# Stage semaphores taken from two standing sets that ScalarE resets, instead of a fresh set preset and cleared by SyncE around every stage

## The chip, the cores and the metric

The kernel runs on one core of a Trainium2 chip, in one launch. The metric is device time in microseconds. In this document PE is TensorE's matmul, PEld its weight load, DVE is VectorE, ACT is ScalarE, POOL is GpSimd and SP is SyncE; a trailing q (SPq, ACTq) is the engine's own instruction queue, where semaphore and branch instructions and DMA issues are shown.

## The reference

A network of four blocks works on one image tensor `x` of (4, 56, 56, 64). Each block adds a convolution-like mixer and then a feed-forward part to the residual:

```python
x = x + neighbourhood_attention(_ln_c(x), ...)      # 7x7 windows, 8 heads, low-rank q and k
t = t + lstm(_ln_t(t), ...)                         # over the 3136 tokens of an image
x = x + sign_conv(_ln_c(x), ...)                    # 3x3, weights and inputs as signs
t = t + gated_experts(_ln_t(t), ...)                # top 2 of 8, silu(h1)*h3
x = x + shifted_window_attention(_ln_c(x), ...)
t = t + sample_experts(_ln_t(t), ...)               # top 2 of 8 for a whole image, then a norm
x = x + dynamic_conv(_ln_c(x), ...)                 # four kernels mixed per image
t = t + gelu_experts(_ln_t(t), ...)                 # top 2 of 8
```

The order of the parts is fixed: each reads the sum that the part before it leaves. The change leaves all of this arithmetic as it is.

## The kernel before, in words

The residual lies in SBUF as `X` for the whole run, with a transposed, normed copy in `xT`. Each part of the network is one or more stages: a norm (`norm_stage`, `norm_rows_stage`), a projection, the mixer itself, an addition back (`add_back_stage`), a router, an expert loop, and so on. Within a stage the code of each engine is written by hand, in a block with one function per engine, and engines wait for each other by semaphores alone. A block ends with a meeting of all engines: each drains and adds to a counter, POOL waits for the full count and then lets all go on. So no stage begins before the one ahead has ended on every engine.

`Stage` (L112) hands out a `Tools` object, whose `sems` (L92) allocates semaphores by name. Every wait in the kernel is written against `ONE` plus a count, so a semaphore has to stand at 1 when a stage begins. Before the change `sems` opens a block of its own in which SP adds 1 to each new semaphore (L100), which ends with a meeting (L96). When the stage is over, `Stage` opens another block in which SP clears each of them (L124), with a meeting too (L120). A stage thus has three meetings: after the presets, after the work, after the clears. The stage `lstm` calls `sems` four times (L381, in a loop at L503, L544), and `sign_add` and `dyn_add` stand inside the stages `sign_conv` and `dyn`, whose semaphores are cleared together with theirs.

Names that the steps below touch: `na_qkv`, `na` and `na_out` are the neighbourhood attention; `lstm`, `lstm_add`; `sign_conv`, `sign_add`; `gated_router`, `gated_seat`, `gated`, `gated_out` are the gated experts; `win`, `win_add`; `sample_ffn`, `sample_out`; `dyn`, `dyn_add`; `gelu_router`, `gelu_split`, `gelu`; `final` (L2956) stores the result. A norm begins on DVE at L158. `gated_router` writes filler rows by a DMA that its end does not wait for (L1405); POOL waits for it in `gated_seat` ahead of its scatter (L1526). The engine code stays word for word the same; its lines in the changed file are 20 higher.

Of the kernel before, what the change touches and what calls it, by code (L numbers as in the profile page):

```python
# [34 lines left out]
class Count:  # L35
# [6 lines left out]
    def __init__(self, eng, sem):  # L42
        self.eng, self.sem, self.total, self.base, self.n = eng, sem, 0, 0, 0
        self.pending = None
# [32 lines left out]
ONE = 1  # L77


class Tools:  # L80


    def __init__(self, env, name, stack):
        self.nc, self.name, self.stack, self.blocks, self.taken = env.nc, name, stack, ExitStack(), []

    def sb(self, n, shape, dt=F32):
        return self.stack.enter_context(self.nc.sbuf_tensor(f"{self.name}_{n}", shape, dt))
# [3 lines left out]

    def sems(self, names, suffix=""):  # L92

        s = {n: self.stack.enter_context(self.nc.semaphore(f"{self.name}_{n}{suffix}")) for n in names.split()}
        self.taken += s.values()
        with self.nc.Block() as block:  # L96
            @block.sync
            def _(sp):
                for sem in s.values():
                    sp.sem_inc(sem, ONE)  # L100
        return s

    def block(self):
        return self.nc.Block()
# [6 lines left out]
@contextmanager  # L111
def Stage(env, name):  # L112

    with ExitStack() as stack:
        st = Tools(env, name, stack)
        yield st
        st.blocks.close()
        if st.taken:

            with env.nc.Block() as block:  # L120
                @block.sync
                def _(sp):
                    for sem in st.taken:
                        sp.sem_clear(sem)  # L124


def norm_stage(env, name, eps, xT, renorm=False, std2_all=None, steps=None):

    nc = env.nc
    with Stage(env, name) as st:
        s = st.sems("centered squared variance root normed transposed copied chain variance2 root2")
        G2 = 2 * CG
# [99 lines left out]
def norm_rows_stage(env, name, eps, xT, rows, blank, sorted_rows, renorm=False, std2_all=None):  # L234

    nc = env.nc
    with Stage(env, name) as st:
        s = st.sems("centered squared variance root normed transposed copied high lowered chain variance2 root2 blanked")  # L240
        G2 = 2 * CG
# [96 lines left out]
def add_back_stage(env, name, yT):  # L338

    nc = env.nc  # L340
    with Stage(env, name) as st:
        s = st.sems("transposed added")
        psT = [st.ps(f"psT{k}", [P, 1024]) for k in range(2)]
        block = st.open_block()

        @block.tensor
        def _(pe):
            for i in range(NCH):
                if i > 1:

                    pe.wait_ge(s["added"], ONE + i - 1)
                for g in range(CG):
                    c0 = i * CCOL + g * P
                    last = nc.tensor.transpose(psT[i % 2][:, g * P:(g + 1) * P], yT[:, c0:c0 + P], env.ident[:, :])
                last.then_inc(s["transposed"], 1)

        @block.vector
        def _(dve):
            for i in range(NCH):
                dve.wait_ge(s["transposed"], ONE + i + 1)  # L360
                x = env.X[:, i * 2 * CG:(i + 1) * 2 * CG, :]
                nc.vector.tensor_tensor(x, psT[i % 2][:, 0:CCOL].rearrange("p (g c) -> p g c", c=C), x, ALU.add).then_inc(s["added"], 1)
# [2568 lines left out]
def setup_stage(env):  # L2931

    nc = env.nc
    with Stage(env, "setup") as st:
        s = st.sems("loaded cleared made")
        block = st.open_block()

        @block.sync
        def _(sp):
            x = env.d["x"].rearrange("b h w c -> (b h w) c").rearrange("(a g p) c -> a p g c", a=2, p=P)  # L2940
            Xv = env.X[:, :, :].rearrange("p (g a) c -> p a g c", a=2)
            for a in range(2):
                sp.dma_start(Xv[:, a], x[a]).then_inc(s["loaded"], 16)
            sp.wait_ge(s["loaded"], ONE + 32)

        @block.gpsimd
        def _(pool):
            nc.gpsimd.memset(env.ones[:, :], 1.0).then_inc(s["made"], 1)
            nc.gpsimd.memset(env.ident[:, :], 0.0).then_inc(s["cleared"], 1)
            pool.wait_ge(s["cleared"], ONE + 1)  # L2950
            nc.gpsimd.affine_select(out=env.ident[:, :], in_=env.ident[:, :], compare_op=ALU.not_equal, fill=1.0,
                                    base=0, pattern=[[-1, P]], channel_multiplier=1).then_inc(s["made"], 1)
            pool.wait_ge(s["made"], ONE + 2)


def store_stage(env, out):  # L2956
    nc = env.nc
    with Stage(env, "final") as st:
        s = st.sems("stored")
        block = st.open_block()  # L2960

        @block.sync
        def _(sp):
            o = out.rearrange("b h w c -> (b h w) c").rearrange("(a g p) c -> a p g c", a=2, p=P)
            Xv = env.X[:, :, :].rearrange("p (g a) c -> p a g c", a=2)
            for a in range(2):
                sp.dma_start(o[a], Xv[:, a]).then_inc(s["stored"], 16)
            sp.wait_ge(s["stored"], ONE + 32)

        @block.gpsimd  # L2970
        def _(pool):
            for sem in [env.seated, env.blanked, env.spared] + env.put:
                pool.sem_clear(sem)

def program(nc, d, out, stages=None):
    env = Env()
    env.nc, env.d = nc, d
    with ExitStack() as ctx:
        env.ctx = ctx
        env.X = ctx.enter_context(nc.sbuf_tensor("X", [P, 2 * NG, C], F32))  # L2980
        env.ident = ctx.enter_context(nc.sbuf_tensor("ident", [P, P], F32))
        env.ones = ctx.enter_context(nc.sbuf_tensor("ones", [P, P], F32))
        env.xT = ctx.enter_context(nc.sbuf_tensor("xT", [P, HALF], F32))
        env.seated = ctx.enter_context(nc.semaphore("seated"))
        env.blanked = ctx.enter_context(nc.semaphore("blanked"))
        env.spared = ctx.enter_context(nc.semaphore("spared"))
        env.put = [ctx.enter_context(nc.semaphore(f"put{b}")) for b in range(2)]
        setup_stage(env)
        for name in stages or STAGES:
            STAGES[name](env)  # L2990
        store_stage(env, out)


def lstm_layer(env):
# [105 lines left out]
```

## Time and profile before

| | |
|---|---|
| median of 3 runs | 4008.72 us (4005.91 to 4012.25) |
| the profiled execution | 4015.16 us |
| its span, first to last instruction | 4013.4 us |
| granted TensorE clock over the span | 0.843 |
| semaphores preset and cleared by SP | 324 each |
| blocks for presets, blocks for clears | 33, 30 |

The profiled execution is 6.44 us longer than the median of the runs; 1.8 us of it lie outside the span. Rows give times from the span's start. Semaphore instructions and meetings are not counted as busy time on the page, so they have to be looked for by their lines.

### The profile page before, as it was taken

To read this page: it belongs to the slowest core of one execution; us is meant where nothing else is said; L and a number is where in the kernel's file an instruction comes from. 1 tells how busy PE (TensorE), PEld (TensorE's weight loads), DVE (VectorE), ACT (ScalarE), POOL (GpSimd) and SP (SyncE) were. 2 spreads that over 40 slices of the span, in tenths; PEclk is the share of its full clock that TensorE was granted. 3 is DMA by queue.
4 is the path that set the end of the run, shared out by engine and by line. 5 is a ranking of instruction groups with operands and counts; after the bars stand their busy time and mean duration, and the time that the engine had idled before them with its cause. 6 is when DMAs were issued, how large, how long until landed. Compare 5 with 4: busy or idle time off the path is not lost. (4 is left out here: it accounts for less than half of the span.)

```text
span 4013.4 us, 52965 instructions
## 1 busy us (share of the span) xinstructions
PE 2787.5 (69%) x16925; PEld 1455.4 (36%) x16926; DVE 2342.5 (58%) x2776; ACT 1334.7 (33%) x1818; POOL 573.3 (14%) x767
## 2 busy tenths in 40 slices
PE   3299999999937644000999992789846385498997
PEld 2145454454426523000333330566622344222222
DVE  4698888888644645400666665577763714455554
ACT  2311111111024322000555552455633201377775
POOL 0000000000000002776455552100000100000000
PEclk9599999999969975555999996799968696699998
DMA  4600000000020009301000002000000000100001
GB/s 79 131 3 2 5 5 2 5 5 3 5 38 0 0 15 71 77 26 40 24 28 28 29 27 73 12 0 0 0 8 0 14 0 1 27 0 0 0 0 32
DMA packets 157660, 81.66 MB, mean 20 GB/s; under 512 B 126242, under 2 KB 147284, under 8 KB 156436
## 3 DMA queue, kind: packets, MB, share of 16 engines
q1 hardware_dynamic: 144148, 66.79, 8.8%
q0 software_dynamic: 13440, 13.99, 1.1%
q8 instruction: 35, 0.57, 0.1%
q14 instruction: 37, 0.30, 0.0%
HBM read 45.90 MB, written 34.84 MB: 20 GB/s over the span
## 5 line engine op out<-in xcount | busy, mean ns | idle before, releaser
L887 PE MATMUL na_psO<-xT,ident 128*128 128x448 f32 x1470 | 611.8, 573 | 63.9 <-DVE xT L697 63.9
L1899 DVE SCALAR_TENSOR_TENSOR gated_hid<-gated_psL,gated_undo,gated_sl 128x512 f32<-128x512 f32 x280 | 209.9, 750 | 413.1 <-ACT gated_sl L1857 407.4
L887 PEld LDWEIGHTS na_psO<-xT,ident 128*128 128x128 f32 x1470 | 294.8, 203 | 358.8 <-issue 267.2
L2926 DVE TENSOR_TENSOR gelu_hid<-gelu_gate,gelu_act 128x896 f32<-128x896 f32 x224 | 244.0, 1092 | 224.3 <-PE gelu_psY L2836 120.9
L693 DVE TENSOR_TENSOR xT<-na_sc,na_v 128x2800 f32<-128x2800 f32 x105 | 322.5, 3071 | 49.5 <-PE na_psO L887 39.6
L2894 ACT ACTIVATE gelu_act<-gelu_psU,gelu_b,gelu_undo 128x896 f32<-128x896 f32 x224 | 245.1, 1097 | 105.1 <-PE gelu_psU L2853 104.9
L1857 ACT ACTIVATE gated_sl<-gated_psU,gated_undo 128x512 f32<-128x512 f32 x280 | 192.4, 687 | 238.3 <-PE gated_psL L1781 238.3
L1731 POOL DMA_INDIRECT gated_y_rows<-gated_yr,gated_to x224 | 215.7, 963 | 214.8 <-DVE gated_yr L1889 161.7
L815 ACT ACTIVATE na_sc<-na_psS 128x392 f32<-128x392 f32 x105 | 52.1, 497 | 579.8 <-PE na_psS L875 579.8
L1781 PE MATMUL gated_psU<-gated_xs,gated_w 128*128 128x512 f16 x672 | 203.7, 385 | 34.1 <-DVE gated_hid L1899 33.3
L1529 POOL DMA_INDIRECT gated_sorted_x<-gated_in_rows,gated_in_seat x196 | 209.2, 1067 | 117.4 <-issue 62.2
L2853 PE MATMUL gelu_psU<-gelu_xs,gelu_w 128*128 128x448 f16 x896 | 218.9, 371 | 0.9 <-ACT gelu_act L2894 0.9
L2836 PE MATMUL gelu_psY<-gelu_hid,gelu_w 128*64 128x448 f32 x896 | 216.3, 564 | 4.6 <-DVE gelu_hid L2926 4.6
L1769 PE MATMUL gated_psX<-gated_ident,gated_xr 128*128 128x128 f16 x224 | 21.9, 221 | 244.6 <-DMA gated_xr<-gated_sorted_x 244.6
L1794 PE MATMUL gated_psY<-gated_hid,gated_wd 128*64 128x512 f32 x672 | 180.9, 617 | 0.0
L693 DVE TENSOR_TENSOR na_prod<-na_q,na_k 128x1400 f32 (+1 forms) x105 | 169.5, 1615 | 3.7 <-DVE na_pair L723 1.6
L1781 PE MATMUL gated_psL<-gated_xs,gated_w 128*128 128x512 f16 x560 | 168.1, 382 | 0.0
L875 PE MATMUL na_psS<-na_pair,ident 128*128 128x392 f32 x420 | 158.8, 501 | 0.0
L1015 POOL MEMSET na_out_w<- 128x128 f32 x1 | 0.2, 205 | 1050.3 <-POOLq L96 1050.3
L2853 PEld LDWEIGHTS gelu_psU<-gelu_xs,gelu_w 128*128 128x128 f16 x896 | 74.3, 102 | 198.9 <-issue 82.8
L1841 ACT ACTIVATE gated_xs<-gated_psX 128x512 f16<-128x512 f16 x56 | 32.9, 588 | 315.3 <-PE gated_psX L1769 315.3
L1781 PEld LDWEIGHTS gated_psU<-gated_xs,gated_w 128*128 x672 | 49.7, 97 | 199.1 <-issue 198.1
(505 smaller groups left out, 4746.4 us busy)
## 6 DMA issues: line engine op xcount, KB each, us to landing
gated_sorted_x<-gated_in_blank SPq DMA_DIRECT2D x1, 7392.0 KB, 25.0
gated_xr<-gated_sorted_x SPq DMA_DIRECT2D x56, 132.0 KB, 2.1
gated_out_y<-gated_y_rows SPq DMA_DIRECT2D x14, 448.0 KB, 4.7
gated_y_rows<-gated_yr,gated_to POOLq DMA_INDIRECT x224, 2.1
na_rows_o<-na_turned SPq DMA_DIRECT2D x60, 56.0 KB
na_rows_v<-na_qkv_rows SPq DMA_DIRECT2D x14, 224.0 KB, 3.2
xT<-na_rows_v SPq DMA_DIRECT2D x8, 392.0 KB, 15.5
gated_sorted_x<-gated_in_rows,gated_in_seat POOLq DMA_INDIRECT x196, 2.2
```

The source lines that it names most:

```text
L693: nc.vector.tensor_tensor(main, near(slice(E, E + MID), [P, K, n, MID]), slide(far[:, row, :, :]), ALU.mult).then_inc(sem, 1)
L887: last = nc.tensor.matmul(psO[parity][:, 0:HD * W], env.ident[:, :], ring[b][:, l].rearrange("p c j -> p (c j)"), start=(kr == 0 and l == ...
L1529: nc.gpsimd.indirect_dma_start(out=sorted_rows[:, :], out_offset=bass.IndirectOffsetOnAxis(ap=seat[k][:, t:t + 1], axis=0), in_=rows[k][:, ...
L1731: nc.gpsimd.indirect_dma_start(out=y_rows[:, :], out_offset=bass.IndirectOffsetOnAxis(ap=to[k][:, q:q + 1], axis=0), in_=yr[k][:, q, :], i ...
L1781: last = nc.tensor.matmul(ps[:, :], w13[p][:, bass.ds(e, 1), c0:c0 + P].rearrange("p a n -> p (a n)"), xs[k][:, :], start=(p == 0), stop=( ...
L1794: last = nc.tensor.matmul(psY[k][(j % 2) * C:(j % 2 + 1) * C, :], wd[k][:, j * C:(j + 1) * C], hid[k][j][:, :], start=(r == 0), stop=(r == 2))
L1857: nc.scalar.activation(sl[j % 2][:, :], psU[j % 2][:, :], ACT.Silu, scale=undo1[:, :]).then_inc(s["silu"], 1)
L1899: nc.vector.scalar_tensor_tensor(hid[k][j][:, :], psL[j % 2][:, :], undo3[:, :], sl[j % 2][:, :], ALU.mult, ALU.mult).then_inc(s["prod"], 1)
L2836: last = nc.tensor.matmul(psY[h * C:(h + 1) * C, 0:TC], w2[:, e, j, :], hid[k % 2][:, h, :], start=False, stop=(k % NS == NS - 1))
L2853: last = nc.tensor.matmul(psU[k % 2][:, bank(h)], w1[p][:, e, j * HT:(j + 1) * HT], xs[h][:, cols(t)], start=(p == 0), stop=(p == 1))
L2894: nc.scalar.activation(act_out[k % 2][:, :, :], both(psU[k % 2]), ACT.Gelu, bias=b1[:, e, j:j + 1], scale=undo[:, :]).then_inc(s["gelu"], 1)
L2926: nc.vector.tensor_tensor(hid[k % 2][:, :, :], gate[(t * NE + e) % 2][:, :, :], act_out[k % 2][:, :, :], ALU.mult).then_inc(s["prod"], 1)
```

## The change

A program has two sets of 30 semaphores, made once. At the start of the kernel `first_sets` presets all 60 on SP, in a block; at its end `last_sets` clears all 60 in a block. A stage that asks for semaphores takes the set whose turn it is, by position. At its first call `sems` flips the turn and issues, on ACT and outside any block, a clear and an increment for every semaphore that the stage before used of the other set. Further calls within a stage take the next places of the same set and issue nothing. The blocks for presets and clears of each stage are gone.

```diff
     def sems(self, names, suffix=""):
 
-        s = {n: self.stack.enter_context(self.nc.semaphore(f"{self.name}_{n}{suffix}")) for n in names.split()}
-        self.taken += s.values()
-        with self.nc.Block() as block:
-            @block.sync
-            def _(sp):
-                for sem in s.values():
-                    sp.sem_inc(sem, ONE)
-        return s
+        env = self.env
+        if not self.taken:
+
+            env.turn = 1 - env.turn
+            for sem in env.sets[1 - env.turn][0:env.used[1 - env.turn]]:
+                self.nc.scalar.sem_clear(sem)
+                self.nc.scalar.sem_inc(sem, ONE)
+        names = names.split()
+        first, self.taken = self.taken, self.taken + len(names)
+        env.used[env.turn] = self.taken
+        return {n: env.sets[env.turn][first + i] for i, n in enumerate(names)}
...
         yield st
         st.blocks.close()
-        if st.taken:
-
-            with env.nc.Block() as block:
-                @block.sync
-                def _(sp):
-                    for sem in st.taken:
-                        sp.sem_clear(sem)
+
+
+SET = 30
+
+
+def first_sets(env):
+
+    nc = env.nc
+    env.sets = [[env.ctx.enter_context(nc.semaphore(f"set{k}_{i}")) for i in range(SET)] for k in range(2)]
+    env.turn, env.used = 0, [0, 0]
+    with nc.Block() as block:
+        @block.sync
+        def _(sp):
+            for sem in env.sets[0] + env.sets[1]:
+                sp.sem_inc(sem, ONE)
+
+
+def last_sets(env):
+
+    with env.nc.Block() as block:
+        @block.sync
+        def _(sp):
+            for sem in env.sets[0] + env.sets[1]:
+                sp.sem_clear(sem)
...
+        first_sets(env)
         setup_stage(env)
         for name in stages or STAGES:
             STAGES[name](env)
         store_stage(env, out)
+        last_sets(env)
```

On SP, from the load of `X` through `na_norm` to `na_qkv`, the order before is this (`ISA` is a semaphore clear; increments and meetings are not listed, but each has a branch into its block and out):

```order
L2943 DMA X<-in_x 128x49x64 x2
L117 UNCONDITIONAL_BRANCH
L121 UNCONDITIONAL_BRANCH
L124 ISA x3
L120 UNCONDITIONAL_BRANCH
L97 UNCONDITIONAL_BRANCH
L96 UNCONDITIONAL_BRANCH
L121 UNCONDITIONAL_BRANCH
L124 ISA x10
L120 UNCONDITIONAL_BRANCH
```

In the changed kernel the same stretch, to the first load of `na_qkv`, is:

```order
L2963 DMA X<-in_x 128x49x64 x2
L120 UNCONDITIONAL_BRANCH
L619 UNCONDITIONAL_BRANCH
L624 DMA na_qkv_w<-in_L_conv_Wq 64x32 x2
L625 DMA na_qkv_bias<-in_L_conv_bq 128x32
```

SP's clears and presets between stages are gone, and its load stands next to the end of the stage ahead.

On ACT, at the end of `na` and the beginning of `na_out`, there stood before:

```order
L827 ACTIVATE na_turned<-na_ps 56x8x128 x2
L759 UNCONDITIONAL_BRANCH
L1045 UNCONDITIONAL_BRANCH
L1052 ACTIVATE na_out_oT<-na_out_psT 128x896 x7
L1000 UNCONDITIONAL_BRANCH
```

There stands now (L99 is a clear that `sems` issues; the increments between the clears are not listed):

```order
L847 ACTIVATE na_turned<-na_ps 56x8x128 x2
L779 UNCONDITIONAL_BRANCH
L99 ISA x24
L1065 UNCONDITIONAL_BRANCH
L1072 ACTIVATE na_out_oT<-na_out_psT 128x896 x7
L1020 UNCONDITIONAL_BRANCH
L99 ISA x9
```

Here 24 entries of the set that `na` used are cleared on ACT ahead of its first ACTIVATE of `na_out`, and the 9 of `na_out` ahead of the norm that follows.

On ACT, from `sample_ffn` into `sample_out` and on into `dyn_norm`, the changed kernel has:

```order
L2353 UNCONDITIONAL_BRANCH
L99 ISA x18
L2576 UNCONDITIONAL_BRANCH
L2583 ACTIVATE sample_out_sq<-sample_out_psT 128x896 x7
L2585 ACT_TABLE_LOAD
L2585 ACTIVATE sample_out_std<-sample_out_var 128x98
L2543 UNCONDITIONAL_BRANCH
L99 ISA x12
```

The 18 and the 12 clears are new; the work around them stands where it stood. Over the whole program ACT has 323 clears with an increment each that it did not have. The rows of PE, DVE and POOL read as before but for line numbers.

## Rows read from the trace of the kernel before

**Rows 1.** The page: span, and busy time of three engines (share, instructions)

```profile
span 4013.4 us, 52965 instructions
PE 2787.5 (69%) x16925; PEld 1455.4 (36%) x16926; DVE 2342.5 (58%) x2776; ACT 1334.7 (33%) x1818; POOL 573.3 (14%) x767
```

**Rows 2.** Lines 96, 100, 120, 124: count, ns min/median/max, first and last start

```profile
L96 SPq EVENT_SEMAPHORE  x33: 17/17/17, 1.1 to 3996.4; - x33
...
L100 SPq EVENT_SEMAPHORE  x324: 17/17/17, 0.8 to 3996.1; - x162
...
L120 SPq EVENT_SEMAPHORE  x30: 17/17/17, 19.1 to 4013.3; - x30
...
L124 SPq EVENT_SEMAPHORE_RANGE_CLEAR  x324: 25/25/49, 18.7 to 4013.1; - x162
```

**Rows 3.** What SP waited for in meetings: us in total, times, longest

```profile
SPq L96 <- PEq L96: 5.8, 33, 0.2
SPq L120 <- PEq L120: 5.3, 30, 0.2
```

**Rows 4.** The longest run of presets and of clears, stage win

```profile
L100 SPq EVENT_SEMAPHORE  x27: 17/17/17, 2523.5 to 2525.0; - x27
...
L124 SPq EVENT_SEMAPHORE_RANGE_CLEAR  x27: 25/25/25, 2949.4 to 2950.9; - x27
```

**Rows 5.** The pause from lstm to lstm_add: ACT let go at both ends

```profile
L545 ACTq EVENT_SEMAPHORE  x1: 17/17/17, 1386.1 to 1386.1; - x1
...
L96 ACTq EVENT_SEMAPHORE  x1: 17/17/17, 1388.1 to 1388.1; - x1
```

**Rows 6.** Timeline at starts of stages (start, us, engine, line, idle before)

```profile
1.28 7.41 SPq L2943 DMA_DIRECT2D X<-in_x  x2
...
1388.16 3.70 PEld L354 LDWEIGHTS lstm_add_psT<-ident,lstm_h_hs 128*128 128x128 f32 x21 [4.82 <-issue]
...
1489.13 1.51 PEld L354 LDWEIGHTS sign_add_psT<-ident,sign_conv_yT 128*128 128x128 f32 x14 [1.92 <-issue]
...
2951.52 3.69 PEld L354 LDWEIGHTS win_add_psT<-ident,xT 128*128 128x128 f32 x21 [10.27 <-issue]
...
2962.59 6.69 DVE L158 TENSOR_REDUCE sample_norm_mean<-X 128x98 f32<-128x6272 f32 x1 [1.47 <-PEq L96]
```

**Rows 7.** The shortest pause, sign_conv to sign_add: ACT let go at both ends

```profile
L1105 ACTq EVENT_SEMAPHORE  x1: 17/17/17, 1488.7 to 1488.7; - x1
...
L96 ACTq EVENT_SEMAPHORE  x1: 17/17/17, 1489.0 to 1489.0; - x1
```

**Rows 8.** Timeline: SP's first DMA of a stage and ACT's first work in it

```profile
1111.13 10.49 SPq L1006 DMA_DIRECT2D na_out_rows<-na_rows_o  x4
...
1122.13 0.92 ACT L1052 ACTIVATE na_out_oT<-na_out_psT 128x896 f32<-128x896 f32 x1 [17.20 <-PE na_out_psT L1028]
...
3113.14 0.83 SPq L2527 DMA_DIRECT2D sample_out_gamma<-in_L_ffn_gamma  x2
...
3121.85 0.92 ACT L2563 ACTIVATE sample_out_sq<-sample_out_psT 128x896 f32<-128x896 f32 x1 [14.98 <-PE sample_out_psT L2536]
```

**Rows 9.** ACT's timeline where it loads a table at once, sample_ffn

```profile
2999.53 1.28 ACT L2479 ACT_TABLE_LOAD   x1 [2.32 <-PEq L96]
3008.16 0.23 ACT L2479 ACTIVATE sample_ffn_r<-sample_ffn_r 1x32 f32<-1x32 f32 x1 [7.35 <-DVE sample_ffn_r L2364]
```

**Rows 10.** POOL's clears in final

```profile
L2973 POOLq EVENT_SEMAPHORE_RANGE_CLEAR  x5: 38/38/47, 3996.4 to 3996.7; - x5
```

**Rows 11.** Presets of gelu_norm

```profile
L100 SPq EVENT_SEMAPHORE  x10: 17/17/17, 3338.3 to 3339.3; - x10
```

**Rows 12.** DMA between 1550 and 1612 us, 40 slices of 1.55 us

```profile
GB/s 121 7 12 6 6 5 5 5 6 16 4 4 5 6 6 6 6 5 6 4 2 14 7 5 5 5 4 2 1 0 0 0 0 0 0 0 0 0 0 203
```

**Rows 13.** TensorE's granted clock (PEclk) at the start of the second lstm pass

```profile
core 0: us, PE busy (x) PEld busy (x) DVE busy (x) ACT busy (x) POOL busy (x), PEclk, DMA share, GB/s
...
1285.34:1288.70 3.36, 3.20 (x9) 2.94 (x10) 1.62 (x7) 0.20 (x1) 0.00 (x0) 0.50 0.01 2
```

More of the change, by code:

```diff
@@ L83, in __init__ @@
     def __init__(self, env, name, stack):
-        self.nc, self.name, self.stack, self.blocks, self.taken = env.nc, name, stack, ExitStack(), []
+        self.env, self.nc, self.name, self.stack, self.blocks, self.taken = env, env.nc, name, stack, ExitStack(), 0
     def sb(self, n, shape, dt=F32):
```

## The prediction

> **What bounds the kernel now.** I read the page first, to see that no single engine does. Over a span of 4013.4 us PE is busy for 69%, DVE for 58%, ACT for 33% [rows 1]: the stages have different limits, and time in which no engine works can hide between them. So the next view was the lines that the change takes out, one by one. Line 96 is the meeting after presets, line 120 the one after clears: SP passes them 33 and 30 times, and between them issues 324 presets and 324 clears [rows 2]. Third, the chain around one change of stage. The meeting that ends the last block of `lstm` lets ACT go at 1386.1; the meeting after the next presets lets it go at 1388.1 [rows 5]; PE's first weight load of `lstm_add` begins at 1388.16 [rows 6]. In these 2.0 us SP clears 26 semaphores and presets 2, and all else stands still. I call this a pause. The reader is to see that a pause is pure path: everything before it has ended by the meeting, and what follows begins about 0.1 us after its end.
>
> I read the 34 pauses of the trace in the same way, from the release of the meeting ahead of the first preset or clear to the release of the last: between stages they take from 0.34 us (`sign_conv` to `sign_add`, 1488.7 to 1489.0 [rows 7]) to 2.76 us (`na` to `na_out`); with the one at either end of the kernel they are 53.5 us in sum.
>
> **The removed part, worked out a second way.** SP waits 5.8 us in the 33 meetings after presets and 5.3 us in the 30 after clears, 0.176 us in each [rows 3]. The longest runs have 27 presets in 1.5 us from first to last start, and 27 clears in 1.5 us [rows 4]: 1.5/26 = 0.058 us from one to the next, though an instruction itself is shown with 17 or 25 ns [rows 2]. A block of n semaphores then takes (n + 1) x 0.058 + 0.176 us, the extra step being the way into and out of it. Over all: 648 x 0.058 = 37.6, 63 x 0.058 = 3.7, meetings 11.1, together 52.4 us. The two ways differ by 1.1 us. That fits hitches within some runs: the 10 presets of `gelu_norm` take 1.0 us where 9 steps of 0.058 are 0.5 [rows 11]; I found five runs longer by 0.35 to 0.41 us. I take 53.5.
>
> **What is added at the ends.** `first_sets` presets 60 semaphores ahead of the load of `X`, which now is issued at 1.28 us [rows 6] and which the first norm waits for; `last_sets` clears 60 after the result is stored. Nothing runs beside either. Each is a block of 61 x 0.058 + 0.176 = 3.7 us, so 7.4 us of new pause in place of the first and last of before (0.43 and 0.33 us, which are in the 53.5).
>
> **What is added on ACT.** ACT issues 323 clears and 323 increments in runs of two per semaphore of the stage before. The trace has no such run on ACT. From below the price is nothing, since it may lie wholly beside other engines' work; as a row, SP's 0.058 per instruction, so 0.116 per semaphore; POOL's five clears in `final` take 0.3 us over four steps [rows 10], 0.075 each, which gives 0.15 per semaphore. ACT's semaphore instruction in a meeting is shown with 17 ns, as SP's [rows 2, 5], so I take 0.116; twice that, 0.23, is my upper bound.
>
> The cover, at the stages where a run is long or the time to it short. `na_out` has 24 to do: SP's first DMA goes out at 1111.13 and ACT's first work begins at 1122.13 [rows 8], 11.0 us later, since it waits for DMA and then PE; the run takes 2.8 us, or 5.5 at the upper bound. `sample_out` has 18: 8.7 us to ACT's first work [rows 8], against 2.1 or 4.1. `win_add` and `lstm_add` have 27 and 26 but no work for ACT; there ACT only must be at the meeting that ends the stage. `win_add`'s weight load begins at 2951.52 and the next stage's DVE reduction at 2962.59 [rows 6], of which some 1.2 us is the pause between; 27 semaphores take 3.1 or 6.2 of the 9.9 us that are left. Four stages begin with a table load on ACT, which the run pushes back. In `sample_ffn` the load starts at 2999.53, takes 1.28 us, and then ACT waits 7.35 us for DVE [rows 9]; the run of 10 is 1.2 to 2.3 us, within that wait. The other three wait longer than 12 us. In the norms ACT waits for DVE's reduction of 6.69 us [rows 6] before anything else. The two passes of `lstm`, where ACT starts at once, issue nothing, as their semaphores come from further calls. So the run ends last nowhere; the cover would be gone first in `win_add`, at 9.9/27 = 0.37 us per semaphore. I cost it at nothing.
>
> The Trainium skill, page "Advanced Engine Details and Errata", section "Clock Domains", gives the sequencers of SP and ACT the same clock. By that ACT's price would be SP's; no run here shows it yet.
>
> **What else moves.** SP goes from the end of a stage straight to its next DMA, so each stage's loads are issued earlier by the pause, as is all other work; relative to each other they stay. One transfer crosses an end of a stage: the filler rows of `gated_router`, which POOL waits for in `gated_seat`. DMA traffic is at zero for ten slices of 1.55 us before it rises again at the end of that window [rows 12], so the filler had landed some 15 us before the scatter began, and a pause less of slack changes nothing. Of TensorE's clock: at the start of the second `lstm` pass, after a pause of 1.2 us, 3.36 us went at half the clock with PE busy for 3.20 [rows 13]. If the shorter gap kept it at 2.4 GHz, up to 1.6 us would come back; I count none of it.
>
> **The sum.** 53.5 - 7.4 = 46.1 us. The profiled execution would fall from 4015.16 to 3969.1 us; it is 6.44 us above the median of the runs, so the median falls from 4008.72 to 3962.6, a gain of 1.15%. I forecast 3963 us.
>
> **Rivals.**
>
> 1. *Stalls at the start take the place of the pause.* While SP resets semaphores, each other engine stands at a meeting with nothing to do but read ahead. The Trainium skill, page "Runtime: NRT & Kernel Launch", section "Instruction fetch mechanics", says that reading ahead is sequential and that a taken branch to code outside the window held on chip stalls the engine for a fetch; every engine branches into its part of each block. By that rule the pauses covered such stalls. As rows of this kernel: a hitch costs about 0.4 us [rows 11]; at each of 33 starts that is 13.2 us, and the time is 3962.6 + 13.2 = 3976 us. Against it, after the shortest pause of 0.34 us PE's load begins 0.13 us after the release at 1489.0 [rows 6, 7], the same as after 2.0 us in `lstm_add`. The trace does not bear the rule out at those places, but both are small stages. 13%.
>
> 2. *Slower: ACT's resets become the beginning of each stage.* It would be one mechanism, an ACT run that every stage waits for. At 0.116 per semaphore it costs 323 x 0.116 = 37.5 us if nowhere covered, and the kernel is still 8.6 us faster; from 46.1/323 = 0.143 per semaphore on it is slower, at my upper bound by 74.3 - 46.1 = 28 us: 4037 us. The covers named above speak against it; in most stages ACT's first work waits for another engine for far longer. 2%.
>
> 3. *The pauses at stages that begin with a load were hidden anyway.* Then the change would not bring what it removes there. Those pauses, where SP's DMA is the first thing that leads on (`na_qkv`, `na`, `na_out`, the loads of `lstm`, `sign_conv`, the gated stages, `win`, `sample_out`, the gelu stages and `final`), sum to about 28 us; the time would be 3962.6 + 28 = 3991 us. Against it: SP issues the DMA about 0.1 us after the release (1111.13 and 3113.14 [rows 8]), never before it, and engines wait for it to land. 4%.
>
> **How the numbers follow.** The forecast's own case has 76%: 3963, with about 11 us to each side, from the step (0.1 us of rounding over 26 steps, 2.5 us over 648), from the runs' own spread of 6.3 us, and from TensorE's clock falling differently at starts of stages. Rival 1 has 13%, rival 3 has 4%, rival 2 has 2%, and 5% is left for a gain beyond the first case's side. To hold 8 in 10 with rival 1 partly in it, the range is 3952 to 3978. What a measurement of this kernel can tell from no change is about 0.2%, 8 us. The first case, rivals 1 and 3 and the larger gain are all faster by more than that: with a little taken off for partial mixtures, 96% faster, 2% same, 2% slower.
>
> **What the profile after would show.** Right: no clears or presets of SP but 60 at either end; work of the next stage, or SP's first DMA, about 0.1 us after the meeting that ends a stage; ACT's runs at 0.116 us per semaphore, over before ACT is waited for; the stages themselves as long as before; 3.3 us more ahead of the load of `X`. Wrong: an engine other than ACT that begins over 0.3 us after the release without a wait (rival 1), an idle stretch that ends on ACT at a start or at a meeting (rival 2), a first load that lands no earlier (rival 3), or PE-heavy stages that last longer because the granted clock differs.

## The result, and the profile after

The changed kernel takes 3964.55 us (median of 4 runs, 3957.34 to 3970.08) against 4010.01 us (4005.91 to 4012.25) of the kernel before on the same chip: a ratio of 0.9887, with a 95% interval from 0.9868 to 0.9906. That is 45.5 us less, 1.13%; the forecast was 3963 us, 1.15% less.

The page of the profiled execution (3957.34 us), span and busy times:

```profile
span 3955.3 us, 52089 instructions
PE 2768.5 (70%) x16925; PEld 1444.6 (37%) x16926; DVE 2342.2 (59%) x2776; ACT 1334.9 (34%) x1818; POOL 572.2 (14%) x767
```

Against [rows 1] the span is 58.1 us shorter, though DVE and ACT have as much to do as before. So the time came out of stretches in which nothing was busy, and some out of PE, of which more below.

The semaphore instructions of the changed kernel by line (count, ns min/median/max, first and last start):

```profile
L99 ACTq EVENT_SEMAPHORE_RANGE_CLEAR  x323: 41/41/46, 22.0 to 3936.8; - x162
...
L135 SPq EVENT_SEMAPHORE  x60: 17/17/17, 0.8 to 4.2; - x60
...
L144 SPq EVENT_SEMAPHORE_RANGE_CLEAR  x60: 25/25/34, 3951.7 to 3955.0; - x60
```

In place of the 648 instructions of SP in [rows 2] there are 60 at each end, and on ACT 323. Not 646: the trace has no increment of its own on ACT. The clear and the increment that follows it came out as one instruction.

Next the meetings ahead of three stages (`na_out`, `lstm_add`, `sign_add`), each by ACT being let go, and the timeline at the starts of stages (start, us, engine, line, what, idle before it):

```profile
L779 ACTq EVENT_SEMAPHORE  x1: 17/17/17, 1094.8 to 1094.8; - x1
...
L565 ACTq EVENT_SEMAPHORE  x1: 17/17/17, 1365.1 to 1365.1; - x1
...
L1125 ACTq EVENT_SEMAPHORE  x1: 17/17/17, 1462.9 to 1462.9; - x1
```

```profile
4.61 7.44 SPq L2963 DMA_DIRECT2D X<-in_x  x2
...
1094.87 9.71 SPq L1026 DMA_DIRECT2D na_out_rows<-na_rows_o  x4
...
1105.07 0.92 ACT L1072 ACTIVATE na_out_oT<-na_out_psT 128x896 f32<-128x896 f32 x1 [13.64 <-PE na_out_psT L1048]
...
1365.15 1.57 PEld L374 LDWEIGHTS lstm_add_psT<-ident,lstm_h_hs 128*128 128x128 f32 x8 [2.48 <-issue]
...
1462.94 0.64 PEld L374 LDWEIGHTS sign_add_psT<-ident,sign_conv_yT 128*128 128x128 f32 x6 [1.58 <-issue]
...
2918.87 6.69 DVE L178 TENSOR_REDUCE sample_norm_mean<-X 128x98 f32<-128x6272 f32 x1 [0.32 <-PEq L120]
...
2954.75 1.28 ACT L2499 ACT_TABLE_LOAD   x1 [1.25 <-PEq L120]
2962.40 0.23 ACT L2499 ACTIVATE sample_ffn_r<-sample_ffn_r 1x32 f32<-1x32 f32 x1 [6.37 <-DVE sample_ffn_r L2384]
```

The meeting that ends the work of a stage is now followed at once by the next stage: the trace has the release itself at 1365.02 for `lstm_add`, and PE's load begins at 1365.15; before, 2.0 us of SP's resets lay between [rows 5, 6]. DVE waited 1.47 us for the first reduction of `sample_norm` [rows 6] and waits 0.32 us now. `X`, at the other end, is loaded 3.33 us later than before. From release to release the block of `first_sets` takes 3.75 us and that of `last_sets` 3.54 us, 7.3 together. With the 53.5 us of pauses gone, that is 46.2 us off the path.

That leaves 11.9 us of the 58.1 for the stages themselves, and 11.0 of these are in one, `na`. The stages `na`, `lstm_add` and `win_add` by stretch (us of the stretch; busy us of PE, PEld, DVE, ACT, POOL, each with its count; granted clock of TensorE as a share of 2.4 GHz; DMA share and GB/s), first before and then after:

```profile
112.72:1108.26 995.54, 877.30 (x2550) 460.03 (x2550) 821.48 (x921) 148.57 (x139) 0.00 (x0) 0.92 0.07 15
1388.03:1397.95 9.92, 7.84 (x49) 6.59 (x49) 7.36 (x7) 0.00 (x0) 0.00 (x0) 0.84 0.01 2
2951.39:2961.28 9.89, 7.83 (x49) 6.58 (x49) 7.36 (x7) 0.00 (x0) 0.00 (x0) 0.85 0.01 2
```

```profile
110.17:1094.76 984.59, 862.71 (x2550) 452.61 (x2550) 821.22 (x921) 148.61 (x139) 0.00 (x0) 0.94 0.07 15
1365.02:1375.61 10.59, 8.85 (x49) 7.82 (x49) 7.45 (x7) 0.00 (x0) 0.00 (x0) 0.73 0.01 2
2908.21:2918.71 10.50, 8.74 (x49) 7.64 (x49) 7.61 (x7) 0.00 (x0) 0.00 (x0) 0.74 0.00 0
```

In `na` PE is busy for 14.6 us less with the same 2550 matmuls, at a granted clock of 0.94 instead of 0.92, while DVE has the same work and time. In the two additions it is the other way: each is 0.6 us longer at a lower granted clock. The forecast had neither. Whether the change makes them is a question for the experiments.

### The profile page after: what moved, and what is told of

The parts are those of the page before. It is cut to its first block and busy times, and to the rows that moved or that the text cites. A ratio compares the mean times of both kernels' runs of the same rounds, so it can differ in the third digit from the quotient of the medians.

```text
span 3955.3 us, 52089 instructions
## 1 busy us (share of the span) xinstructions
PE 2768.5 (70%) x16925; PEld 1444.6 (37%) x16926; DVE 2342.2 (59%) x2776; ACT 1334.9 (34%) x1818; POOL 572.2 (14%) x767
## 5 line engine op out<-in xcount | busy, mean ns | idle before, releaser
L907 PE MATMUL na_psO<-xT,ident 128*128 128x448 f32 x1470 | 598.2, 562 | 66.4 <-DVE xT L717 66.4
```

The source lines that it names most:

```text
L907: last = nc.tensor.matmul(psO[parity][:, 0:HD * W], env.ident[:, :], ring[b][:, l].rearrange("p c j -> p (c j)"), start=(kr == 0 and l == ...
```

## The experiments

My theory: the gain is the pauses and nothing else, less the two end blocks; ACT's resets are free as long as ACT is done before anything waits for it; `na` differs from one execution to the next whatever the kernel. The rivals: the change shortens `na`; ACT's resets cost something already; the engine that resets doesn't matter; the meetings, not SP's work, were the price.

**The changed kernel once more (again), no edit.**

> The changed kernel once more, as the measure for the others. Theory (the pauses between stages were pure path, and ACT's resets lie beside other work): 33 stages and two end blocks of 3.75 and 3.54 us in the profile, 3957 to 3970 us as in its first runs; the stage na between 984 and 996 us, since only TensorE's granted clock moved it. Rival (the change itself shortened the stage na by 11 us): na again 984 to 986 us.

It took 3965.8 us (3956.23 to 3970.86, 5 runs), 0.9897 of the kernel before (0.9881 to 0.9912), or 40.3 us less than the 4006.08 us that the kernel before took beside it. `na` in its profile:

```profile
110.33:1108.42 998.09, 878.00 (x2550) 459.50 (x2550) 821.50 (x921) 148.62 (x139) 0.00 (x0) 0.92 0.07 15
```

The same code takes 13.5 us more in `na`, at the clock of the kernel before. Two further profiles of the kernel before were taken for this and the two additions.

> The kernel before, profiled once more, to see which differences of stages belong to the change. Theory (stage lengths move with TensorE's granted clock from execution to execution): na differs from its 995.5 us by some us, and lstm_add and win_add may show 10.5 us instead of 9.9. Rival (the change lengthens the two add stages): they show 9.9 us again.

> The same a third time: na somewhere between 984 and 998 us by the theory; lstm_add and win_add at 9.9 us by the rival.

They took 4005.74 and 4011.64 us. `na` in the first and in the second:

```profile
113.19:1105.61 992.42, 873.93 (x2550) 457.80 (x2550) 821.33 (x921) 148.53 (x139) 0.00 (x0) 0.92 0.07 15
```

```profile
113.13:1109.16 996.03, 877.64 (x2550) 459.24 (x2550) 821.48 (x921) 148.54 (x139) 0.00 (x0) 0.92 0.07 15
```

So `na` takes 992.4 to 996.0 us in three profiles of the kernel before and 984.6 to 998.1 in two of the changed one: the 11 us are not the change's. The sum of all stages, pauses left out, is 3959.2, 3949.7 and 3955.6 us before, 3947.2 and 3960.8 after, so 3954.8 and 3954.0 in the mean, with most of the spread in `na` and `win`. The other 31 stages together, which show it best, take 2538.1 to 2539.8 us before and 2538.0 to 2538.2 after. What is left over, the pauses and ends, is 54.2 to 54.3 us before and 8.1 after in each of these profiles: 46.2 us, without the noise of the stages.

The two additions are another matter. They take 9.8 to 10.0 us in all three profiles of before and 10.5 to 10.6 in both of the changed kernel. At the start of `lstm_add` before and after, cut where the granted clock rises:

```profile
1388.03:1391.11 3.08, 2.92 (x14) 2.86 (x15) 1.09 (x1) 0.00 (x0) 0.00 (x0) 0.50 0.00 0
1391.11:1397.95 6.84, 4.91 (x37) 3.73 (x35) 6.26 (x6) 0.00 (x0) 0.00 (x0) 1.00 0.01 2
```

```profile
1365.02:1370.78 5.76, 5.60 (x27) 5.45 (x28) 3.03 (x3) 0.00 (x0) 0.00 (x0) 0.50 0.01 4
1370.78:1375.61 4.83, 3.25 (x24) 2.37 (x22) 4.42 (x5) 0.00 (x0) 0.00 (x0) 1.00 0.00 0
```

PE begins the stage at 1.2 GHz in both, after 4.75 us of idling before and 2.40 us now. Before, 2.4 GHz came 3.1 us into the stage; now, 5.8 us. Why it comes later after the shorter pause is not shown. It costs about 1.2 us in the two additions. Other stages move as steadily in these five profiles: `sign_conv` takes 52.2 to 52.3 us in place of 53.0 to 53.1, `na_norm` 38.4 to 38.5 in place of 39.2, and `sample_ffn` 111.7 in place of 111.0. The last is not the work of ACT's resets: with six times as many of them (below) `sample_ffn` takes 111.05 us.

**The ends on ACT beside the loads (ends).** SP presets three semaphores at the start, the rest is preset by ACT while `X` is loaded, and all but one are cleared by ACT while the result is stored.

```diff
-            for sem in env.sets[0] + env.sets[1]:
+            for sem in env.sets[1][0:3]:
                 sp.sem_inc(sem, ONE)
...
-            for sem in env.sets[0] + env.sets[1]:
-                sp.sem_clear(sem)
+            sp.sem_clear(env.sets[env.turn][0])
...
+        for sem in env.sets[0] + env.sets[1][3:]:
+            nc.scalar.sem_inc(sem, ONE)
...
+        for sem in env.sets[1 - env.turn] + env.sets[env.turn][1:]:
+            nc.scalar.sem_clear(sem)
```

> The 57 presets that the first stage does not need go to ACT beside the load of X, and 59 of the last clears go to ACT beside the store. Theory: the two end blocks fall from 3.75 and 3.54 us to about 0.43 and 0.33 us, 6.5 us less, some 3958 us, with setup and final as long as before (17.5 and 16.6 us). Rival (ACT's runs are late for the meetings that end setup and final): 57 steps of 0.1 us are 5.7 us and must show as a longer setup or final; no gain.

3958.67 us (3949.75 to 3961.13), a ratio of 0.988 (0.9863 to 0.9897). ACT's presets and clears, and SP's first load:

```profile
L2956 ACTq EVENT_SEMAPHORE  x57: 17/17/17, 1.2 to 5.0; - x57
...
L2982 ACTq EVENT_SEMAPHORE_RANGE_CLEAR  x59: 41/41/41, 3940.6 to 3944.5; - x59
```

```profile
1.27 7.12 SPq L2964 DMA_DIRECT2D X<-in_x  x2
```

`X` is loaded at 1.27 us again, as before the change; ACT has cleared by 3944.5, while the store, issued at 3939.18, holds the stage open until 3955.68. The two blocks take 0.43 and 0.32 us in place of 7.3, and the last stage 16.95 in place of 16.62 us, as the store goes out 0.44 us after the release and not 0.11: 6.2 us off the path. The medians differ by 7.1 us, with intervals that overlap; the blocks in the trace are the firmer evidence. It has the lowest median of the versions run here.

**ACT's resets three times, and six times (x3, x6).** Each clear and increment is issued three or six times on end, so only their number is changed.

```diff
-                self.nc.scalar.sem_clear(sem)
-                self.nc.scalar.sem_inc(sem, ONE)
+                for _ in range(3):
+                    self.nc.scalar.sem_clear(sem)
+                    self.nc.scalar.sem_inc(sem, ONE)
```

> Each clear with its increment is issued three times on ACT. Theory: the longest run, 27 semaphores in win_add, takes 27 x 0.297 = 8.0 us of that stage's 10.5; nothing is uncovered, the time stays within 3957 to 3970 us. Rival (ACT's resets are the beginning of each stage): 2 x 323 x 0.099 = 64 us more, about 4028 us.

> Each clear with its increment is issued six times on ACT, 0.594 us for a semaphore. Theory: the cover is gone at four places and nowhere else: win_add 27 x 0.594 = 16.0 us against 10.5 (5.7 more), lstm_add 15.4 against 10.6 (5.1 more), sample_out 10.7 against 8.7 (2.1 more), dyn_add 9.5 against 8.9 (0.8 more); 13.7 us in all, about 3978 us. Rival (ACT's resets are the beginning of each stage): 5 x 323 x 0.099 = 160 us more, about 4124 us.

Three times: 3960.23 us (3958.0 to 3973.74), ratio 0.9897 (0.9876 to 0.9917), as the changed kernel. Six times: 3980.61 us (3975.61 to 3986.1), ratio 0.9941 (0.9925 to 0.9957), 14.8 us more than without. The run of `win_add` with three, and the stretch of that stage:

```profile
L100 ACTq EVENT_SEMAPHORE_RANGE_CLEAR  x81: 41/41/41, 2912.3 to 2920.2; - x81
```

```profile
2912.17:2922.81 10.64, 8.86 (x49) 7.88 (x49) 7.45 (x7) 0.00 (x0) 0.00 (x0) 0.72 0.00 0
```

With six, the run, the meeting that it holds up, and the first work after it:

```profile
L100 ACTq EVENT_SEMAPHORE_RANGE_CLEAR  x162: 41/41/41, 2923.1 to 2939.2; - x162
...
L121 POOLq EVENT_SEMAPHORE  x2: 17/17/17, 2939.4 to 2939.4; - x2
L121 ACTq DRAIN  x1: 14/14/14, 2939.3 to 2939.3; - x1
```

```profile
2939.60 6.69 DVE L179 TENSOR_REDUCE sample_norm_mean<-X 128x98 f32<-128x6272 f32 x1 [6.20 <-PEq L121]
```

81 instructions are over 2.6 us ahead of the end of the stage, and it is as long as ever. 162 take 16.1 us, 0.1 us each; ACT's drain comes last, POOL lets all go 0.1 us after it, and DVE has waited 6.20 us where it waits 0.32. The stage grew from 10.5 to 16.49 us, `lstm_add` from 10.54 to 15.89, `sample_out` by 2.4, `dyn_add` by 0.8: 14.6 us in these four. In `sample_out` ACT's first work comes 2.4 us later, right behind the last reset (3095.6 and 3095.71 us). So the resets are free as they stand, with room for three times as many, and there is a point where they come out one for one.

**The meetings back, without the resets (meet).** Each place where a block of presets or clears stood gets an empty block.

```diff
     def sems(self, names, suffix=""):
 
         env = self.env
+        with self.nc.Block():
+            pass
...
         st.blocks.close()
+        if st.taken:
+            with env.nc.Block():
+                pass
```

> The 33 and 30 meetings are put back as empty blocks at their old places, with ACT still resetting the sets. Theory (a pause is a block of (n + 1) steps and a meeting): an empty block costs 0.058 + 0.176 = 0.23 us, 63 of them 14.7 us, about 3980 us; the other 38 us of the old pauses were the semaphores' own steps on SP. Rival (the meetings were the price, whatever stands in them): most of the 46 us comes back, 4000 us and more. Rival (the pauses hid stalls at the starts of stages): the empty blocks hide some of them again, well under 10 us more.

3991.72 us (3988.06 to 3992.4, 5 runs), ratio 0.9963 (0.9949 to 0.9977): 25.9 us more than the changed kernel's 3965.8, where my theory had 14.7. (This and the next run were on another chip; the kernel before took 4006.49 us there, against 4006.08.) The theory's size was wrong. The change from `na_norm` to `na_qkv`: the end of the norm (line 122) and the two empty blocks (124 and 95), with the trace's own figures, a digit finer than the rows, in the text behind:

```profile
L122 POOLq EVENT_SEMAPHORE  x2: 17/17/17, 62.3 to 62.3; - x2
...
L124 SPq DRAIN  x1: 7/7/7, 62.5 to 62.5; - x1
...
L124 PEldq DRAIN  x1: 13/13/13, 62.5 to 62.5; - x1
...
L95 POOLq EVENT_SEMAPHORE  x2: 17/17/17, 62.9 to 63.0; - x2
...
L95 SPq DRAIN  x1: 7/7/7, 62.8 to 62.8; - x1
...
L95 PEldq DRAIN  x1: 8/8/8, 62.9 to 62.9; - x1
```

From 62.33 to 63.00 us two empty blocks pass, 0.33 us each. In the first, SP's drain is at 62.47 and PE's at 62.54; POOL collects at 62.59 and lets go at 62.67. So this empty meeting waits for PE, and SP is there 0.07 us earlier; PE's drain is the last in 58 of the 63 such blocks. Together they take 23.1 us: 55 of them 0.33 to 0.36 us each, and eight 0.43 to 0.72, with SP late in three of these and another engine in the rest. So the meetings alone are 23.1 us of the 53.5, and the other 30.4 were SP's resets beyond them. The rival that gave all to the meetings is wrong, but its share is larger than my theory's 14.7; the rival that expected well under 10 us is out.

**SP resets in place of ACT (sp).** No meeting comes back; SP issues the resets as ACT did.

```diff
-                self.nc.scalar.sem_clear(sem)
-                self.nc.scalar.sem_inc(sem, ONE)
+                self.nc.sync.sem_clear(sem)
+                self.nc.sync.sem_inc(sem, ONE)
```

> SP instead of ACT issues the clears and increments at the start of a stage, with no meetings. Theory (stages that begin with a load wait for SP's first DMA): 192 of the 323 semaphores stand ahead of such a load, at 0.1 us each 19 us more, between 12 and 21 because some loads land before they are needed; about 3980 us. Rival 3 of the prediction (the pauses at those stages were hidden anyway): no change, 3957 to 3970 us.

3978.14 us (3967.86 to 3985.85), ratio 0.993 (0.9907 to 0.9952), 12.3 us more than with ACT, at the low end of what was expected. At the start of `na_out`, SP's resets; then SP's timeline there, and that of the unedited changed kernel (again), whose stages began at 1108.45 and 1108.42:

```profile
L99 SPq EVENT_SEMAPHORE_RANGE_CLEAR  x24: 25/25/29, 1108.6 to 1110.2; - x24
```

```profile
1110.30 9.82 SPq L1026 DMA_DIRECT2D na_out_rows<-na_rows_o  x4
```

```profile
1108.53 9.83 SPq L1026 DMA_DIRECT2D na_out_rows<-na_rows_o  x4
```

SP does a reset in 0.07 us (1.6 us over 23 steps), where ACT takes 0.1, and still costs more: the first load goes out 1.77 us later and `na_out` ends later, 42.42 us long in place of 39.85. `final` grew by 1.3 us, `sample_out` by 1.2, `gated_router` by 0.9, and `gated_seat`, `gated`, `gelu_split` and `gelu` by 0.7 each; all of these begin with a load of SP. `gated_out` grew by 1.9, but it varies by 3 us from one profile to another. The clear cases are `na_out` (39.1 to 40.0 us in the nine other profiles), `final` (16.6 to 17.0, now 17.89), `gated_router` (63.0 to 63.6, now 64.45) and `gelu_split` (19.9 to 20.1, now 20.74). These four are 5.4 us; the two profiles differ by 6.8 in all, and the rest of the 12.3 between the medians is not traced to a stage. The engine matters, and the loads of these four were on the path.

## Why the prediction was right, and where its sizes were off

*The pauses, 53.5 us.* Right. They are gone, work begins 0.11 to 0.16 us after the release that ends the stage ahead, and pauses and ends differ by 46.2 us in five profiles of the two kernels, as forecast (46.1). That the median came within 1.6 us of 3963 is in part luck: the four runs spread over 13 us, and the repeat was 40.3 us below the kernel before, not 45.5.

*The second way to the sum, n + 1 steps of 0.058 us and a meeting of 0.176.* Right where SP comes last, and only there. A block of 3 presets takes 0.43 us (0.41 by the formula) and one of 60 takes 3.75 (3.71). At n = 0 it gives 0.23, and an empty block takes 0.33: its fixed part is not a cost that stands by itself, since PE's way to the meeting runs beside SP's resets. Used to price 63 meetings alone it gave 14.7 us in place of 23.1, which is 8.4 of the 11.2 us that the run with empty blocks missed by. The forecast did not suffer, as it took the 53.5 us read from the releases.

*The end blocks, 7.4 us.* 7.3 measured, and `X` later by 3.33 us where 3.3 was forecast.

*ACT's price, 0.116 us per semaphore for two instructions.* Right in kind, off in size and in count: one instruction of 41 ns, 0.098 us from one to the next (0.89 us over the nine steps of `sample_ffn`). Alone, an increment or a clear takes ACT 0.067 us from one to the next (57 in 3.8 us and 59 in 3.9 in the run with the ends on ACT), where SP takes 0.058. Four of the runs have a hitch of 0.39 us besides, all under cover. That ACT's price would be SP's, which I had read out of the equal clock of their sequencers (the Trainium skill, page "Advanced Engine Details and Errata", section "Clock Domains"), did not hold here: the same instruction takes SP 25 ns and 0.072 us from start to start, ACT 41 ns and 0.098. Here the equal clock did not make an equal step.

*The cover.* Right. ACT's first work stands where it stood: in `na_out` 10.3 us after the release, since it waits for PE. In `sample_ffn` the table load goes 1.0 us back, to 1.1 us after the release, and the wait behind it shrinks from 7.35 us [rows 9] to 6.37. That the cover ends first in `win_add`, at 0.37 us per semaphore, fits what the two multiples show: 0.30 there costs nothing, 0.59 costs 6.0 us.

*The stages as long as before.* Right for their sum, not for each: the two additions are longer by 0.6 us (granted clock 0.73 and 0.74 for 0.84 and 0.85), `sign_conv` is shorter by 0.8 (0.80 for 0.78) and `na_norm` by 0.7. For `na_norm` the row gives 1.00 in both, but the trace shows a matmul every 0.21 us for the first 4.9 us of PE's work before, for the first 3.0 us now, and every 0.11 us after that. `sample_ffn` is longer by 0.7 at 0.80 in both, with PE busy for 71.0 us in place of 70.3; that stays open. At the start of the second `lstm` pass, where the prediction left up to 1.6 us open [rows 13], the granted clock went from 0.50 to 0.56 in the same 3.36 us, and the pass took 98.75 us against 98.65: no gain. The profiled execution, at 3957.34 us, is 11.8 us below the 3969.1 forecast for it; 11.0 of that is `na`, which the experiments put down to the execution and not to the change.

*The rivals.* Stalls at the starts (13%): none. In each of the 33 stages, every engine whose first work or DMA comes within 1.5 us of the release starts as long after it as before, to 0.02 us, but for ACT's four table loads, which stand 1.0 to 1.3 us back behind its resets. PE's first load in `lstm_add` and `sign_add` comes 0.13 us after the release, and SP's first DMA of `na_out` 0.11 us after. The rule behind it, a stall for a taken branch out of the stretch held on chip (the Trainium skill, page "Runtime: NRT & Kernel Launch", section "Instruction fetch mechanics"), costs nothing that can be seen there. Whether any of these branches leaves that stretch, and whether a fetch is behind the 0.39 us hitches inside runs, no run shows. Resets as the start of every stage (2%): wrong as the kernel stands; at six times the number ACT's run ends last in four stages. Pauses at load-led stages hidden anyway (4%): wrong, since such stages take as long from the release as before (`na_out` 39.9 to 40.0 us in all five profiles), and SP's resets ahead of those loads make `na_out` and `final` longer by 2.6 and 1.3 us.

## What to carry to other kernels

Price a serial step between stages by its whole stretch from release to release, since semaphore work shows no busy time, and move it to an engine whose first work in the next stage waits for others; then test the cover by multiplying the step until the time moves. Where several engines run into one meeting, a formula fitted where one of them is last doesn't price the meeting alone. And compare sums of stages over several profiles before giving a stage's change to the edit: here one stage moved by 13 us with no edit at all.

## What the runs showed that I had not expected

- A clear and the increment right behind it ran as one instruction of 41 ns on ACT (323, not 646), and of 25 ns on SP.
- An empty meeting of all engines takes 0.33 us and waits for PE in 58 of 63 cases.
- `na`, the same 2550 matmuls, took 984.6 to 998.1 us from one execution to another, at a granted clock of 0.94 to 0.92.
- With a pause of 2 us less ahead of it, `lstm_add` takes 0.6 us longer: 2.4 GHz was granted 5.8 us after its start and not 3.1.
